# A token embedding's base product as three f16 products of split operands, moved behind the spline products

### What is the reference?

```
x_flat = x.reshape(b, c, h*w).transpose(0, 2, 1)               # 4096 tokens of 256 channels
base_out = einsum('blc,ec->ble', silu(x_flat), W_base) + b_base
spline = sigmoid(x_flat[..., None] * bases)                    # 3 per channel
spline_proj = einsum('blk,ek->ble', spline.reshape(b, h*w, 3*c), W_spline) + b_spline
h = concatenate([base_out + spline_proj, txt], axis=1)
h = h + attention(layernorm(h))                                # w_qkv, two softmaxes, w_out, rmsnorm
h = h + recurrent(layernorm(h))                                # LSTM, then weighted prefix and suffix sums
```

### What was edited?

The base weights are split once into a high and a low f16 part (ScalarE scales and rounds, VectorE subtracts), and so are the 512 values per partition of `slu` in each chunk: `slu_parts_high` is a copy to f16 on ScalarE, ahead of the next chunk's tanh, and `slu_parts_low` a subtraction on VectorE, behind `normed_rows`. There is one buffer of `slu` parts. The base product of a tile becomes 2 halves times 3 products of parts, all f16, and stands behind the spline products of both tiles, so that the first spline product now opens the accumulator. GpSimd no longer scales the weights.

```diff
--- before.py
+++ after.py
@@ -106,7 +106,8 @@
             return ctx.enter_context(nc.semaphore(name))
 
         wsp = sb("wsp", [P, 2, NB, HALVES, E], F16)
-        wba = sb("wba", [P, HALVES, E])
+        wba32 = hid[:, 0, 0:HALVES * E].rearrange("p (h e) -> p h e", h=HALVES)
+        wba = sb("wba", [P, 2, HALVES, E], F16)
         wqkv = sb("wqkv", [P, 2, HALVES, 3 * P], F16)
         wo = sb("wo", [P, E])
         hbase = sb("hbase", [P, HALVES, NB])
@@ -144,6 +145,7 @@
         spl = sb("spl", [P, NB, HALVES, CH])
         spl_parts = [sb(f"spl_parts{i}", [P, 2, NB, HALVES, CH], F16) for i in range(2)]
         slu = [sb(f"slu{i}", [P, HALVES, CH]) for i in range(2)]
+        slu_parts = sb("slu_parts", [P, 2, HALVES, CH], F16)
         un = [sb(f"un{i}", [P, TPC, E]) for i in range(2)]
         unT = sb("unT", [P, 2, HALVES * CH], F16)
         qt = [sb(f"qt{i}", [P, TPC, P]) for i in range(2)]
@@ -220,6 +222,8 @@
         low_pool = sem("low_pool")
         uhi_ready = sem("uhi_ready")
         silu_ready = sem("silu_ready")
+        slu_high = sem("slu_high")
+        slu_low = sem("slu_low")
         tok_psum = sem("tok_psum")
         h_taken = sem("h_taken")
         stat_a = sem("stat_a")
@@ -329,7 +333,7 @@
             load_x(0)
             for j in SPLINES:
                 sp.dma_start(wsp32[:, j], w_spline[:, j]).then_inc(wsp_in[j], 16)
-            sp.dma_start(wba[:], w_base).then_inc(wba_in, 16)
+            sp.dma_start(wba32, w_base).then_inc(wba_in, 16)
 
             def load_text(c):
                 sp.dma_start(rows[:, tiles(c), :], txt[chunk(c - CI), :].rearrange("(t p) d -> p t d", p=P))\
@@ -419,9 +423,6 @@
                             .then_inc(low_pool, 1)
 
             pool.wait_ge(consts, 8 + HEADS)
-            pool.wait_ge(wba_in, 16)
-            pool.tensor_scalar(wba[:], wba[:], 0.5 * W_SCALE, None, ALU.mult).then_inc(wba_ready, 1)
-            pool.wait_ge(wba_ready, 1)
             splines_low(0)
             split = 0
             def norm_powers(c):
@@ -501,7 +502,7 @@
 
                 act.wait_ge(x_in[k % 2], 16 * (k // 2 + 1))
                 reach(act, tok_psum, k - 1)
-                reach(act, silu_ready, k)
+                reach(act, slu_low, k - 1)
                 act.activation(slu[k % 2][:], xc[k % 2][:], ACT.Tanh, scale=0.5).then_inc(tanh_ready, 1)
                 for n, j in enumerate(SPLINES):
                     reach(act, *((spl_low, k) if n == 0 else (low_pool, k * POOL_NB)))
@@ -513,7 +514,14 @@
                         rows_high(c)
 
             act.wait_ge(hbase_ready, 1)
+            def slu_parts_high(k):
+                act.wait_ge(silu_ready, k + 1)
+                reach(act, tok_psum, k)
+                act.activation(slu_parts[:, 0], slu[k % 2][:], ACT.Copy).then_inc(slu_high, 1)
+
             splines(0, -1)
+            act.wait_ge(wba_in, 16)
+            act.activation(wba[:, 0], wba32, ACT.Copy, scale=0.5 * W_SCALE).then_inc(wba_ready, 1)
             act.wait_ge(gpre_ready, 1)
             for h in range(HALVES):
                 act.activation(wqkv32[:, h, :], wqkv32[:, h, :], ACT.Copy, scale=gpre[:, h:h + 1]).then_inc(wqkv_step, 1)
@@ -552,6 +560,8 @@
                     keys(i - 2)
                     values(i - 2)
                     queries_exp(i - 2)
+                if i <= CI:
+                    slu_parts_high(i - 1)
                 if i < CI:
                     splines(i, i - 1)
                 else:
@@ -638,10 +648,6 @@
             def tokens(k, t):
 
                 out, tok = p_tok[k % 2][:, chunk(t, E)], chunk(t, P)
-                if t == 0:
-                    pe.wait_ge(silu_ready, k + 1)
-                for h in range(HALVES):
-                    pe.matmul(out, slu[k % 2][:, h, tok], wba[:, h, :], start=(h == 0), stop=False)
                 products = [(j, h, wp, sp) for j in SPLINES[:1] for wp, sp in PARTS for h in range(HALVES)]
                 products += [(j, h, wp, sp) for wp, sp in PARTS for j in SPLINES[1:] for h in range(HALVES)]
                 for j, h, wp, sp in products:
@@ -656,8 +662,19 @@
                             pe.wait_ge(spline_ready, k * NB + SPLINES.index(j) + 1)
                         elif (wp, sp) == PARTS[2]:
                             pe.wait_ge(low_pool, k * POOL_NB + SPLINES.index(j))
-                    mm = pe.matmul(out, spl_parts[k % 2][:, sp, j, h, tok], wsp[:, wp, j, h, :], start=False,
-                                   stop=((j, h, wp, sp) == products[-1]))
+                    pe.matmul(out, spl_parts[k % 2][:, sp, j, h, tok], wsp[:, wp, j, h, :],
+                              start=(t == 0 and (j, h, wp, sp) == products[0]), stop=False, skip_group_check=True)
+
+            def base_tokens(k):
+
+                if k == 0:
+                    pe.wait_ge(wba_ready, 2)
+                pe.wait_ge(slu_low, k + 1)
+                for t in range(TPC):
+                    for h in range(HALVES):
+                        for wp, sp in PARTS:
+                            mm = pe.matmul(p_tok[k % 2][:, chunk(t, E)], slu_parts[:, sp, h, chunk(t, P)], wba[:, wp, h, :],
+                                           start=False, stop=False, skip_group_check=True)
                 return mm
 
             def turned_queries(c):
@@ -723,8 +740,6 @@
                 if 0 <= k < CI:
 
                     reach(pe, h_taken, k - 1)
-                    if k == 0:
-                        pe.wait_ge(wba_ready, 1)
                     tokens(k, 0)
                 if i >= 1:
                     turned_rows(i - 1)
@@ -740,7 +755,8 @@
                         mm = pe.matmul(p_c[:, 0:E], w_row[:], bias_rows[0:1, r, :], start=False, stop=(r == 1))
                     mm.then_inc(bias_psum, 1)
                 if 0 <= k < CI:
-                    tokens(k, 1).then_inc(tok_psum, 1)
+                    tokens(k, 1)
+                    base_tokens(k).then_inc(tok_psum, 1)
                 if i >= 1:
                     keys_queries_values(i - 1)
                 if i >= 2:
@@ -854,10 +870,17 @@
                 dve.tensor_tensor(spl_parts[k % 2][:, 1, j], spl[:, j], spl_parts[k % 2][:, 0, j], ALU.subtract)\
                     .then_inc(spl_low, 1)
 
+            def slu_parts_low(k):
+
+                dve.wait_ge(slu_high, k + 1)
+                dve.tensor_tensor(slu_parts[:, 1], slu[k % 2][:], slu_parts[:, 0], ALU.subtract).then_inc(slu_low, 1)
+
             spline_weights(0)
             image_parts(0)
             spline_weights(1)
             spline_weights(2)
+            dve.wait_ge(wba_ready, 1)
+            dve.scalar_tensor_tensor(wba[:, 1], wba32, 0.5 * W_SCALE, wba[:, 0], ALU.mult, ALU.subtract).then_inc(wba_ready, 1)
             dve.wait_ge(wqkv_in, 2 * 16)
             dve.tensor_scalar(gpre[:], gpre[:], W_SCALE, None, ALU.mult).then_inc(gpre_ready, 1)
             dve.wait_ge(consts, 8 + HEADS)
@@ -957,6 +980,8 @@
                     dve.wait_ge(kneg_early, 1)
                     dve.tensor_scalar(kneg[:, 0:1], kmax[:, 0:1], -1.0, None, ALU.mult).then_inc(kneg_early, 1)
                 normed_rows(c)
+                if i <= CI:
+                    slu_parts_low(i - 1)
                 if d >= 0:
                     queries_share(d)
                 if i == 1:
```

### What did one profiled run look like?

One profiled execution on the slowest core, in us unless ns is written; L12 is line 12 of the kernel. 1 busy time (PEld: TensorE's weight loads), 2 busy tenths in 40 slices (PEclk: granted clock), 3 DMA queues, 4 the chain that ended last, 5 costly groups with the idle time before them and its releaser, 6 DMA issues.

```text
span 644.3 us, 22980 instructions; the slowest of 8 cores (637.6 to 644.3 us)
## 1 busy us (share of the span) xinstructions
PE 599.5 (93%) x9452; PEld 560.9 (87%) x9452; DVE 475.1 (74%) x1529; ACT 378.5 (59%) x1215; POOL 271.0 (42%) x433
## 2 busy tenths in 40 slices
PE   2999999999989868999999999999999999999773
PEld 1788888888868668999999999999999999999633
DVE  5679998888649955776777677777776777677794
ACT  4768888886448964544554554454444554454494
POOL 4568888887834513222222222222222222222294
PEclk9989999999979979999999999999999999999997
DMA  5610011100000000000000000000000000000005
GB/s 161 214 36 22 30 36 34 34 18 1 2 1 1 2 1 3 3 4 2 4 4 3 3 3 3 4 4 2 4 3 3 4 3 3 3 3 4 3 0 149
DMA packets 12395, 13.06 MB, mean 20 GB/s; under 512 B 1656, under 2 KB 11262, under 8 KB 12032
## 3 DMA queue, kind: packets, MB, share of 16 engines
q1 hardware_dynamic: 12288, 11.56, 6.2%
HBM read 9.20 MB, written 2.36 MB: 18 GB/s over the span
## 4 chain that ended last, share of the span: by engine, by line
PE 56%; DVE 3%; issue 1%; POOL 1%; ACT 1%; DMA 0%; SPq 0%; DVEq 0%; ACTq 0%; POOLq 0%
PE bank L1351 29%; PE bank L71 27%; PE bank L1385 1%; DVE w L1499 1%; DVE inc L1508 0%; POOL sums L1229 0%; DVE inc L1504 0%; POOL sums L1235 0%; DVE cpair L1445 0%; DMA bwt<-bw 0%; ACT incs L1289 0%; DVE cpair L1440 0%; SPq L1241 0%; ACT gi L1253 0%; ACT sums L1294 0%
## 5 line engine op out<-in xcount | busy, mean ns | idle before, releaser
L1351 PE MATMUL bank<-hop,whh 128*128 128x72 f16 x5712 | 205.6, 198 | 4.4 <-DVE hop L1450 2.4
L1351 PEld LDWEIGHTS bank<-hop,whh 128*128 128x128 f16 x5712 | 200.5, 100 | 5.5 <-DVE hop L1450 3.1
L71 PE MATMUL bank<-xr_words,wih 128*128 128x216 f16 (+2 forms) x1968 | 201.6, 255 | 2.6 <-PEq L101 2.6
L71 PEld LDWEIGHTS bank<-xr_words,wih 128*128 128x128 f16 x1968 | 175.7, 98 | 2.9 <-issue 2.8
L1253 ACT ACTIVATE gi<-bank 128x144 f32<-128x144 f32 x240 | 56.6, 288 | 151.0 <-PE bank L1351 151.0
L1440 DVE SCALAR_TENSOR_TENSOR cpair<-gi 128x72 f32<-128x72 f32 x240 | 49.9, 235 | 90.0 <-ACT gi L1253 90.0
L1140 POOL TENSOR_TENSOR hid<-fo,tc 128x72 f32<-128x72 f32 x128 | 48.4, 399 | 148.7 <-ACT tc L1261 148.7
L1445 DVE TENSOR_TENSOR_SCAN cpair<-fo,cpair 128x144 f32<-128x144 f32 x240 | 97.3, 447 | 0.0
L1140 POOL TENSOR_TENSOR warm_h<-fo,tc 128x72 f32<-128x72 f32 x112 | 41.4, 386 | 126.6 <-ACT tc L1261 126.6
L1261 ACT ACTIVATE tc<-cpair 128x72 f32<-128x72 f32 x240 | 64.4, 268 | 30.9 <-DVE cpair L1445 20.9
L1256 ACT ACTIVATE fo<-bank 128x144 f32<-128x144 f32 x240 | 73.4, 306 | 5.7
(11 more groups left out here) (163 smaller groups left out, 752.1 us busy)
## 6 DMA issues: line engine op xcount, KB each, us to landing
xc<-x SPq DMA_DIRECT2D x16, 256.0 KB, 2.9
out<-inc SPq DMA_DIRECT2D x9, 256.0 KB, 2.7
xr_words<-w_ih SPq DMA_DIRECT2D x1, 1024.0 KB
xr_words<-w_hh SPq DMA_DIRECT2D x1, 1024.0 KB, 6.9
wun_both<-w_spline SPq DMA_DIRECT2D x3, 256.0 KB, 5.4
rows<-txt SPq DMA_DIRECT2D x2, 256.0 KB, 7.0
ekT_both<-w_ih SPq DMA_DIRECT2D x1, 512.0 KB
squares<-w_qkv SPq DMA_DIRECT2D x1, 384.0 KB, 6.9
```

The costliest lines, as they stand in the source:

```text
L71: return pe.matmul(gate_view(bank)[:, g, :, segs], wih[:, wp, kc, half * 4 + pair * 2 + g, :], xr[:, xp, kc, l0:l0 + GROUP, k0 + segs.star ...
L1351: last = pe.matmul(gates(s, half, m // 2)[:, m % 2, k, :], whh[:, part[0], kc, half * 4 + m, :], hop[:, par, part[1], kc, :], start=False, ...
```

### What were the times without the change?

| what | value |
|---|---|
| median of 3 runs | 645.89 us (644.54 to 648.29) |
| the profiled execution, its own time | 646.43 us |
| its span on the slowest core | 644.3 us (637.6 to 644.3 over the cores) |
| TensorE matmul busy | 599.5 us (93%) |
| VectorE busy | 475.1 us (74%) |
| ScalarE busy | 378.5 us (59%) |
| GpSimd busy | 271.0 us (42%) |
| f32 base matmuls, L644 | 128 records, 34.6 us busy |
| f16 spline matmuls, L659 | 576 records, 71.4 us busy |

### Did it help?

Run time went up by 5.2%.

The kernel after takes 679.32 us (median of 10 runs, 676.95 to 682.81), the kernel before in the same comparison 645.91 us. The ratio is 1.052, with a 95% interval of 1.049 to 1.054: 33 us slower, where 641.9 us were forecast. Now and then, with any of these kernels, one die of the chip shows a lower granted clock and the time is some per cent longer; all ratios, and the times given from one or two runs, are of the other runs. The profiled execution has a span of 676.5 us on its slowest core.

The account below looks back on a forecast made before the run. The prediction took TensorE to set the pace, with VectorE close behind. A saving of 6.6 us, less 1.0 at the head and 1.6 held back by VectorE, gave 4.0 us and 641.9 us, range 638.5 to 648.0.

Parts of the forecast that it names:

- TensorE's saving: Steady chunks: twelve f16 matmuls take 1.31 us instead of 1.72, saving 0.41 us a chunk, 6.6 us over 16 chunks.
- VectorE holds back 0.1 us a chunk: Steady chunks: VectorE's added 0.68 us operation mostly fits its slack as waits shrink, costing 0.1 us a chunk, 1.6 in all.
- The rival, a loop longer by the operation's length: VectorE's chain from queries to rows' low part grows 0.68 us: chunk 8.6 us, kernel 651; slower by over 0.5%: 0.16.
- The head: Kernel start: first base product moves into busy time, VectorE has one more weight subtraction; 1 us lost.

### Why was the prediction wrong?

**The main cause.** The new VectorE subtraction of 0.68 us a chunk, placed behind the normalised rows, put `slu` behind the start of GpSimd's next step instead of ahead of it. That reversed which of the two engines is held up, and made VectorE, on whose low part of the rows TensorE waits, the slow one. Added alone to the kernel before, with the f32 products left as they were, it made the kernel 1.063 times as long (1.061 to 1.066); the whole change makes it 1.052 times as long (1.049 to 1.054). Part of the 1.063 goes with a granted clock of 0.93 on four cores; the four at 0.97 had spans of 667.7 to 671.9 us, the changed kernel's cores 668.8 to 676.5, those of the kernel before 637.6 to 644.3. Before, `slu` started ahead of GpSimd's step on the LSTM weights and took 0.68 us, and GpSimd's two residual rows took 2.32 us. After, GpSimd is through with them in 1.39 us and starts its step first, and `slu` takes 0.9 to 2.8 us in 13 of 16 chunks. Over the stage `slu` and the spline's low part grow by 18.9 us. With the same work placed where `slu` still comes first, `slu` was back at 0.68 us in every chunk, and the kernel took 655.7 and 658.4 us beside 643.61 (two runs, 1.019 and 1.023 times as long). A VectorE maximum with a single input in the subtraction's place cost 1.039 (1.036 to 1.041), so most of the loss comes from the place and not from what the added operation reads.

The Trainium skill, SBUF — State Buffer, "Who interferes with whom", says that a VectorE instruction with two SBUF inputs contends with a GpSimd instruction that reads SBUF, and that "Issue order, not op shape, decides who blocks." By the order of issue the traces agree: the same two groups, GpSimd's rows at 1093 ns and `slu` at 684 before, are at 747 and 1092 (median) after. The same section of the Trainium skill calls the port pair that the two engines share an exclusive lock. Beside steps with two tensors the trace agrees (`slu` ended 0.55 us after a step of 2.52 us had ended). Beside GpSimd's scaling steps it does not show it: `slu` started at 92.70 us and ended at 93.79, while the step ran from 92.48 to 94.13 by the profile, in which GpSimd's spans are rough.

**TensorE's saving: right in size, worth nothing.** The forecast took 0.41 us less a chunk, 6.6 us in all, as a gain on the path that sets the end. The size agrees: twelve f16 matmuls take about 1.30 us where 1.31 was computed. But with the products changed and the split made for the first chunk only, a chunk still took 8.27 us and the kernel 650.9 us (one run) beside 642.75. TensorE had no idle time in the kernel before, and VectorE's loop, from the products of queries and keys to the low part of the rows, had the same 8.27 us: its slack was shown as busy time of two tiny operations (0.70 and 1.12 us) that ended only when GpSimd's subtractions did. This step failed first: "no idle time on TensorE" was read as "TensorE alone sets the pace".

**VectorE holds back 0.1 us a chunk: the step that failed most.** The forecast saw that 0.68 us go into 0.57 us of slack, saw an operation on two elements take 1.11 us, and concluded that such inflated lengths would shrink under pressure. It had no term for what the added operation does to those behind it. With GpSimd's weight steps moved behind the stage in both kernels, the chunks without a step were mostly 0.3 to 0.45 us longer in the changed one; with the steps in place the whole change averages 1.9 us a chunk over 16 chunks (30.3 us by the start of the last low part of the rows, which ends the image stage).

**The rival, a loop longer by the operation's length: right in kind, too small.** It gave 8.6 us a chunk and 651 us for the kernel. With GpSimd's weight steps moved behind the stage, chunks took 8.63 and 8.77 us, as it said. What it lacked was the reversed order, which took chunks to between 9.0 and 13.4 us.

**The head: 1 us forecast, about 1 us measured, in part by luck.** The loss was put down to a base product that no longer runs while TensorE waits for weights, and to one more subtraction. With the products alone changed, the last low part began at 164.15 us instead of 163.14, and the steady chunks were equally long. But the first chunk, from the first low part of the rows to the second, took 15.74 us where it was 11.49. There the eighteen spline products took 4.02 us and the twelve base products 2.43, lengths that are 2.13 and 1.47 us in the later chunks; in the kernel before, eighteen took 2.13 us already in this chunk. What brought the difference down again was in part the granted clock of the kernel before: on its slowest core it was 0.81 from 33 to 45 us. On the other die of that run the clock stayed at 1.00 there and the last low part began at 158.8 to 160.8 us; with the products alone changed it began at 160.1 to 164.2 us over the eight cores.

**The clock adds to it.** Behind waits of 3.6 us in the fourth and fifth chunks, the 24 matmuls of keys, queries and values took 2.76 us, where they take 1.50 us elsewhere, and the granted clock was 0.54 from 50.6 to 53.5 us, nearly all of it at the lower level of 1.2 GHz.

```profile
50.66 2.76 PE L712 MATMUL bank<-wqkv,unT 128*128 128x128 f16 x24
```

The Trainium skill, TensorE: Matmul & The Clock Gate, "Part 1: The HAM clock gate", names 1.2 and 2.4 GHz as the two states of the clock gate. The ratio of 2.76 to 1.50 agrees with nearly all of that group having run at the lower one. On VectorE, the way from the low part of the rows to the normalised rows takes 5.5 to 5.8 us in the four chunks of the changed kernel with slower matmuls and 4.2 us in nine others. By that difference the clock is worth some 6 us of the stage, an estimate.

**Where the 33 us arise.** On the slowest cores 30.3 us arise up to the last low part. From the first low part to the fifteenth, 14 chunks, the kernel before takes 123.1 us and the changed one 153.6. Of these 30.5 us, `slu` holds 14.1 and the spline's low part 4.8. The stretch from the normalised rows to `slu` holds 11.4 us, 0.8 a chunk: the subtraction, and one more operation that takes 0.64 us instead of 0.42. The stretch from the low part of the rows to the normalised rows is 4.4 us longer in the first chunk and 4.1 us shorter in the 13 others, which would be the old slack, less what the clock took of it. Taking GpSimd's 11 in-loop weight steps away gave 13.3 us of stage back to the changed kernel and 3.0 us to the kernel before. Of the 20.0 us that remain between those two, four chunks at the remaining long steps hold 13.3 us (11.75, 13.36, 13.38 and 10.26 us against 8.49, 8.99, 8.87 and 9.07): 6.5 in `slu`, 2.9 in the spline's low part, 3.3 in the subtraction's stretch, 0.7 in the stretch in which the slow matmuls lie. The nine chunks behind them hold 4.0, and the first chunk 2.4. The last 3 us of the 33 arise behind the stage and were not traced further.

### What carries over to other kernels?

A chain of waits that names one engine doesn't say that the others have slack: sum the loop of handoffs that feeds it, and count an operation of two elements that takes 1.1 us as a wait with a cause, not as work that will shrink. Before an operation is put on VectorE, look at what GpSimd starts in the next microsecond: an insertion of 0.6 us can exchange who waits for whom, and then costs several times its length. If the work has to be there, compare places; moving the same two operations gave about 20 of 33 us back.

### What did the runs show of the hardware?

- A VectorE maximum with one input, 0.68 us, led to nearly the same lengths of the later `slu` (median 1.10 us) as a subtraction with two inputs (1.09 us).
- A VectorE operation with two inputs from SBUF, 0.68 us alone, took 2.84 us beside a GpSimd operation with two tensors of 1024 elements, 1.64 us beside one of 512, and 1.09 us beside a GpSimd scaling of 512 elements.
- A VectorE operation on two elements took up to 1.1 us beside GpSimd's subtraction, and 0.16 us without it.
- Behind a TensorE wait of 3.6 us the granted clock was 0.54 over 2.9 us, and 24 f16 matmuls took 2.76 us; at 1.00 they took 1.50 us.
- With the VectorE subtraction added to the f32 kernel, the granted clock of the slowest core was 0.81 from 100 to 200 us, while that of another core of the same run was 0.97 and 1.00 over the two halves.
